# Two cross-attentions: probabilities turned in ten blocks of 128 columns, values in 25 pieces

### Which function is being tuned?

```python
scores = jnp.einsum('bhqd,bhkd->bhqk', Q_, K_) / D_HEAD ** 0.5
if use_causal_mask:
    causal = jnp.tril(jnp.ones((Sq, Sk), dtype=bool))
    scores = jnp.where(causal, scores, jnp.float32(-1000000000.0))
sim = jax.nn.softmax(scores, axis=-1)
att = jnp.einsum('bhqk,bhkd->bhqd', sim, V_)
```

### Which lines change?

The 16 x 77 = 1232 columns of a tile's exponentials are taken as one row and transposed in ten blocks of 128 columns (the last of 80): eight blocks in the first half, two in the second. A head may begin in one block and end in the next, so there are 25 pieces (head, block). Each piece has its own 128 x 32 stationary tile of values that holds zeros in the rows of other heads; a head with two pieces accumulates both. The piece tiles are zeroed by GpSimd and filled by 25 transfers from `v_rows`, where the values now land first. Buffers were laid out anew to make room.

```diff
 
+    FLAT = H * SK
+    BLOCKS = -(-FLAT // P)
+    PIECES = [(h, block_) for h in range(H) for block_ in range(h * SK // P, (h * SK + SK - 1) // P + 1)]
+    BY_COLUMN = [[i for i, (h, _) in enumerate(PIECES) if h % HG == part] for part in range(HG)]
+
...
         e = st.sb("e", [P, ER, H, SK])
-    v = st.sb("v", [SK, B, D])
-    probs_t = st.sb("probs_t", [P, 2, H, P])
+    turned_raw = st.sb("probs_t", [P, 2 * BLOCKS * P + B * len(PIECES) * DH])
+    v = turned_raw[:, 2 * BLOCKS * P:].rearrange("p (b i d) -> p b i d", b=B, d=DH)
+    probs_t = turned_raw[:, 0:2 * BLOCKS * P].rearrange("p (a c q) -> p a c q", a=2, c=BLOCKS)
     z2 = st.sb("z2", [P, 2, D])
+    if enter:
+        v_rows = z2[0:SK, :, :]
     if not enter:
         v_bias = z2[:, 0, :]
-        wk_sb = probs_t[:, :, :, :].rearrange("p a h q -> p (a h q)")[:, 0:KT * D].rearrange("p (k d) -> p k d", k=KT)
-        wv_sb = probs_t[:, :, :, :].rearrange("p a h q -> p (a h q)")[:, KT * D:].rearrange("p (k d) -> p k d", k=KT)
+        wk_sb = turned_raw[:, 0:KT * D].rearrange("p (k d) -> p k d", k=KT)
+        wv_sb = turned_raw[:, KT * D:2 * KT * D].rearrange("p (k d) -> p k d", k=KT)
         wq_raw = e[:, :, :, :].rearrange("p a h k -> p (a h k)")[:, 0:KT * D].rearrange("p (k d) -> p k d", k=KT)
...
         normed = st.sb("normed", [P, 2, D])
+        v_rows = normed[0:SK, :, :]
     if enter:
...
+    SPREAD = {3: range(len(PIECES) // 2), 4: range(len(PIECES) // 2, len(PIECES))} if enter else {2: range(len(PIECES))}
...
+        def spread_values(i):
+            h, block_ = PIECES[i]
+            first, last = max(h * SK, block_ * P), min(h * SK + SK, block_ * P + P)
+            sp.dma_start(v[first - block_ * P:last - block_ * P, :, i, :],
+                         v_rows[first - h * SK:last - h * SK, :, h * DH:h * DH + DH]).then_inc(v_spread, 16)
...
                 load_residual(s + 2)
+            if s in SPREAD:
+                sp.wait_ge(v_done, B)
+                sp.wait_ge(v_zeroed, 1)
+            for i in SPREAD.get(s, ()):
+                spread_values(i)
             if not enter and live(s - TA + 1) and s - TA + 1 >= 2:
...
                 split_x(s + 2)
+            if s == (0 if enter else 1):
+                if not enter:
+                    pool.wait_ge(v_done, B)
+                pool.memset(v[:, :, :, :], 0.0).then_inc(v_zeroed, 1)
             if enter and live(s - TI):
...
             act.wait_ge(turned, 2 * m + half + 1)
-            act.copy(probs_t[0:SK, m % 2, half * 2 * HG:(half + 1) * 2 * HG, :],
-                     tp[0:SK, :, :].rearrange("k b (h q) -> k (b h) q", h=HG)).then_inc(left, 1)
+            if half == 0:
+                act.copy(probs_t[:, m % 2, 0:2 * TT, :],
+                         tp[:, :, :].rearrange("k b (c q) -> k (b c) q", c=TT)).then_inc(left, 1)
+            else:
+                act.copy(probs_t[:, m % 2, 2 * TT:BLOCKS, :],
+                         tp[:, 0, 0:(BLOCKS - 2 * TT) * P].rearrange("k (c q) -> k c q", q=P)).then_inc(left, 1)
 
...
                 dve.wait_ge(v_summed, b + 1)
-                dve.tensor_tensor(v[:, b, :], tp[0:SK, b, :], v_bias[0:SK, :], ALU.add).then_inc(v_done, 1)
+                dve.tensor_tensor(v_rows[:, b, :], tp[0:SK, b, :], v_bias[0:SK, :], ALU.add).then_inc(v_done, 1)
 
...
             wait(pe, left, 2 * m + half)
-            for g in (2 * half, 2 * half + 1):
-                for h in range(HG):
-                    last = pe.transpose(tp[0:SK, g % 2, h * P:h * P + P], e[:, m % ER, g * HG + h, :],
-                                        c["ident"][:, :])
+            for block_ in range(2 * TT) if half == 0 else range(2 * TT, BLOCKS):
+                count = min(P, FLAT - block_ * P)
+                last = pe.transpose(tp[0:count, block_ // TT % 2, block_ % TT * P:block_ % TT * P + P],
+                                    e[:, m % ER].rearrange("p h k -> p (h k)")[:, block_ * P:block_ * P + count],
+                                    c["ident"][:, :])
             last.then_inc(turned, 1)
...
                 wait(pe, att_hi_done, m)
-            for g in range(G):
-                for h in range(HG):
-                    head = g * HG + h
-                    last = pe.matmul(att_p[h * DH:h * DH + DH, g, :], v[:, b, head * DH:head * DH + DH],
-                                     probs_t[0:SK, m % 2, head, :], start=True, stop=True)
+            if m == 0:
+                pe.wait_ge(v_spread, len(PIECES) * 16)
+            for turn_ in range(max(len(own) for own in BY_COLUMN)):
+                for part, own in enumerate(BY_COLUMN):
+                    if turn_ >= len(own):
+                        continue
+                    h, block_ = PIECES[own[turn_]]
+                    count = min(P, FLAT - block_ * P)
+                    last = pe.matmul(att_p[part * DH:part * DH + DH, h // HG, :], v[0:count, b, own[turn_], :],
+                                     probs_t[0:count, m % 2, block_, :], start=(block_ == h * SK // P),
+                                     stop=(block_ == (h * SK + SK - 1) // P))
             last.then_inc(weighed, 1)
...
         def leave_rows(m):

```

More of the change, by code:

```diff
@@ L1446, in stage_attend @@
     v_done = st.sem("v_done")
+    v_zeroed = st.sem("v_zeroed")
+    v_spread = st.sem("v_spread")
     x_hi_done = st.sem("x_hi_done")
```

### What did one profiled run look like?

How to read it: one execution, slowest core, us unless ns; L and a number is a source line. 1 busy time by engine, 2 the same in 40 slices (tenths; PEclk the granted TensorE clock), 3 DMA queues, 4 the chain that set the end, 5 groups by cost and what they waited for, 6 DMA issues and landing times.

```text
span 3606.9 us, 56393 instructions
## 1 busy us (share of the span) xinstructions
PE 3525.6 (98%) x21224; PEld 2607.0 (72%) x21224; DVE 1908.9 (53%) x3933; ACT 1444.6 (40%) x2688; POOL 1195.3 (33%) x921
## 2 busy tenths in 40 slices
PE   8998999999999999999999999999999999999999
PEld 7987888888888864445445445447888878888887
DVE  6996333333322257666666666657777743333332
ACT  5786111111122215555555555554656641111111
POOL 3566200000121114454454454465555460000000
PEclk9999999999999979999999999999999999999999
DMA  3444211111235463313313313222223241100010
GB/s 117 130 129 132 71 48 47 47 48 47 76 135 201 174 187 75 78 45 92 78 45 92 78 45 92 57 71 57 82 71 94 67 135 36 35 35 35 35 45 14
DMA packets 227364, 286.68 MB, mean 79 GB/s; under 512 B 26390, under 2 KB 110102, under 8 KB 227120
## 3 DMA queue, kind: packets, MB, share of 16 engines
q1 hardware_dynamic: 224768, 280.50, 25.9%
q10 hardware_dynamic: 2352, 2.88, 0.3%
HBM read 173.49 MB, written 109.31 MB: 78 GB/s over the span
## 4 chain that ended last, share of the span: by engine, by line
PE 50%; issue 5%; POOL 5%; DVE 3%; ACT 1%; DVEq 0%; POOLq 0%; ACTq 0%
PE b_banks L1163 9%; PE b_banks L1181 8%; PE b_banks L1151 7%; PE b_banks L80 7%; PE b_banks L82 7%; PE b_banks L81 7%; PE b_banks L1190 4%; POOL b_e L1636 1%; DVE b_sa_part_max L1057 1%; POOL b_x_lo L1609 1%; POOL b_res L1618 1%; PE b_banks L1197 1%; POOL b_y L1632 1%; ACT b_sa_pt L1104 0%; DVE b_sa_scrap L1060 0%
## 5 line engine op out<-in xcount | busy, mean ns | idle before, releaser
L1104 ACT ACTIVATE b_sa_pt<-b_banks 128x512 f32<-128x512 f32 (+3 forms) x1280 | 607.8, 537 | 477.8 <-PE b_banks L1163 471.8
L1057 DVE TENSOR_REDUCE b_sa_part_max<-b_banks 128x1 f32<-128x512 f32 x768 | 482.4, 682 | 155.7 <-PE b_banks L1151 155.0
L1163 PE MATMUL b_banks<-early_sa_q,early_sa_k 97*128 97x512 f32 (+3 forms) x1280 | 491.2, 402 | 6.0 <-ACT b_sa_pt L1104 5.6
L1151 PE MATMUL b_banks<-early_sa_k,early_sa_q 96*128 96x512 f32 (+3 forms) x1280 | 476.0, 391 | 12.5 <-DVE b_sa_ones L1043 4.7
L1163 PEld LDWEIGHTS b_banks<-early_sa_q,early_sa_k 97*128 97x128 f32 x1280 | 238.9, 190 | 294.6 <-ACT b_sa_pt L1104 151.9
L1060 DVE CUSTOM_DVE_ANT_0 b_sa_scrap<-b_banks,b_sa_mask_row 128x128 bf16<-128x128 f32 (+3 forms) x512 | 235.1, 486 | 174.2 <-PE b_banks L1151 170.2
L1151 PEld LDWEIGHTS b_banks<-early_sa_k,early_sa_q 96*128 96x128 f32 x1280 | 247.8, 194 | 104.2 <-DVE b_sa_part_max L1057 48.9
L336 ACT ACTIVATE b_ff_act_out<-b_banks,cols 128x512 f32<-128x512 f32 x128 | 88.4, 690 | 567.7 <-PE b_banks L82 567.6
L336 ACT ACTIVATE a_ff_act_out<-a_banks,cols 128x512 f32<-128x512 f32 x128 | 88.3, 690 | 563.3 <-PE a_banks L82 563.3
L342 DVE CAST b_ff_h_hi<-b_ff_act_out 128x512 fp32r<-128x512 f32 x128 | 76.7, 599 | 447.7 <-ACT b_ff_act_out L336 447.7
L1014 POOL TENSOR_TENSOR b_sa_acc<-b_sa_acc,b_sa_pt 128x1024 f32<-128x1024 f32 x128 | 304.1, 2400 | 19.6 <-ACT b_sa_pt L1104 18.9
(11 more groups left out here) (241 smaller groups left out, 7733.4 us busy)
## 6 DMA issues: line engine op xcount, KB each, us to landing
early_sa_k<-qk SPq DMA_DIRECT2D x96, 256.0 KB, 4.2
early_sa_q<-qk SPq DMA_DIRECT2D x93, 256.0 KB, 4.6
a_ff_raw<-norm_t SPq DMA_DIRECT2D x64, 256.0 KB, 5.4
qk<-a_ff_w_hi SPq DMA_DIRECT2D x12, 1024.0 KB, 4.2
qk<-a_ff_w_lo SPq DMA_DIRECT2D x12, 1024.0 KB, 6.5
a_x_raw<-in_x_t SPq DMA_DIRECT2D x32, 256.0 KB, 3.8
a_res<-in_x SPq DMA_DIRECT2D x32, 256.0 KB, 3.8
y_a<-a_normed SPq DMA_DIRECT2D x32, 256.0 KB, 2.1
```

What stands on the lines that cost most here:

```text
L1057: dve.tensor_reduce(found, mp[:, i % MP, 0:width], AX_X, ALU.max).then_inc(item_read, 1)
L1104: act.activation(pt[:, g % PT, h, start:CH], sc[:, (g * HG + h) % SC, start:CH], ACT.Exp, scale=SCALE).then_inc(exp_done, 1)
L1151: pe.matmul(mp[:, i % MP, 0:width], qs[n % QR][0:STACK, h, t * P:t * P + P], ks[u][block_][0:STACK, h, 0:width], start=True, stop=True).th ...
L1163: pe.matmul(sc[:, (g * HG + h) % SC, start:CH], ks[u][k // TT][0:STACK + 1, h, k % TT * P:k % TT * P + P], qs[n % QR][0:STACK + 1, h, star ...
```

### How fast was the old version?

| | before |
|---|---|
| median of 3 runs | 3604.36 us (3603.89 to 3606.05) |
| the profiled execution: its time, its span | 3608.57 us, 3606.9 us |
| mean granted TensorE clock | 0.992 |
| TensorE busy | 3525.6 us (98%) |
| VectorE busy | 1908.9 us (53%) |
| ScalarE busy | 1444.6 us (40%) |
| GpSimd busy | 1195.3 us (33%) |

### Did it help?

About level: a run takes 0.34% more time than it did.

| | before | after |
|---|---|---|
| median (8 runs each) | 3604.88 us | 3617.06 us |
| lowest to highest | 3602.43 to 3607.33 us | 3614.17 to 3619.32 us |
| span of the profiled execution | 3606.9 us | 3614.6 us |
| mean granted TensorE clock | 0.992 | 0.991 |
| weight loads and matmuls, each | 21224 | 21992 |

The kernel became slower: the ratio is 1.0034, with a 95% interval of 1.0024 to 1.0045, or 12.2 us. The profiled execution of the kernel before took 3608.57 us, 3.7 us above the median, so the two profiled spans lie only 7.7 us apart.

The account below looks back on a forecast made before the run. VectorE's chain was taken to pace the first cross-attention, TensorE the second. From 3604.4 us, -11.5 (second attention: -10 wait, -1.5 TensorE), -1 (first) and +5 (fill) gave 3597 us, between 3586 and 3610.

Parts of the forecast that it names:

- Fill, +5 us for the zero fill and the transfers: Pipeline fill, both cross-attentions: zero fill and 25 small transfers per attention precede the first value products; +5 us in all.
- The wait for ScalarE's second copy vanishes, -10 us in the second attention: Second cross-attention: value products' weight loads waited 10.4 us for ScalarE's second copy; smaller and sooner, it ends that: -10 us.
- First attention, -1 us: First cross-attention: weight loads' 19.1 us wait goes too, but VectorE sets the pace with unchanged work: only -1 us.
- TensorE's own work, almost unchanged: Each cross-attention tile: six fewer transposes save 0.65 us, nine more value products add about 0.6 us.
- The -1.5 us: Second cross-attention: TensorE's net saving of 0.05 us a tile over 32 tiles.
- The strongest way to a slower kernel: Value products: pieces accumulating in one column group don't overlap, 0.35 us a turn, +1.5 us a tile; 3627 us.

### Why was the prediction wrong?

The change forecast to end at 3597 us ended at 3617.06. The main cause of the slower kernel is the 25 small transfers in each attention that distribute the values into pieces: with them left out (the products then multiply zeros) the kernel took 3600.81 us, 16.2 us less, and was slightly faster than the kernel before, which took 3607.24 us beside it. They are issued one after another on SyncE's queue, 0.82 us each, 20.5 us for 25, while the pipeline fills. In the second attention the next token tiles' loads stand behind twelve and thirteen of them, so that ScalarE waited 10.9 us for one load; issued 5, 9, 8 and 3 at a time there, they left the kernel at 3607.87 us. In the first attention the first value products waited 4.8 us for the last of them. In both fills TensorE's granted clock was then lower than in the kernel before, and what the waits alone cost was not measured.

- **Fill, +5 us for the zero fill and the transfers: this step failed, by its size.** I counted the transfers as small because they move few bytes, and priced the fill as a whole. No row in the prediction said what one costs the queue that issues it, nor what else waits in that queue. The transfers measured +16.2 us: by the traces 5.7 us up to the end of the first attention and up to 11.6 us from there to the second one's first tile.
- **The wait for ScalarE's second copy vanishes, -10 us in the second attention: this step failed outright.** The copy shrank from 1009 to 366 ns and the wait of the weight loads went only from 10.4 to 9.2 us. It was next to no cost. The kernel before and the changed one show the same 0.32 us from the last matmul ahead of the value products to their start, in TensorE's timelines of the second attention:

```profile
2711.61 0.39 PE L82 MATMUL b_banks<-b_wl_hi,b_att_lo 128*128 128x512 f32 x1
2711.93 1.08 PE L2216 MATMUL b_banks<-b_probs_t,b_v 77*32 77x128 f32 x32
```

```profile
2720.26 0.39 PE L82 MATMUL b_banks<-b_wl_hi,b_att_lo 128*128 128x512 f32 x1
2720.58 1.72 PE L2253 MATMUL b_banks<-b_probs_t 128*32 128x128 f32 x50
```

  A matmul of that form is followed 0.23 us later by the next one, so at most 0.09 us a tile is open there, whoever is waited for. The weight loads' idle time ran beside running matmuls. The matmuls themselves waited for that copy 1.3 us in all in the second attention, by the same view of the kernel before (us, times); I read the wrong row of the two:

```profile
  PE a_banks L2216: 11.2, 30
...
  PE b_banks L2216: 1.3, 2
```

- **First attention, -1 us: too small, because its pace was read wrong.** The forecast held that VectorE alone sets the pace there, though TensorE was the busier of the two in the stretch it read (48.29 against 47.06 of 50 us). With nine products a tile fewer the time from the first tile's second copy to the last tile's fell from 270.8 to 261.1 us (both without the transfers), though VectorE's work was the same. And with the transfers left out the last copy started at 318.8 us, where the kernel before had 324.3: 5.5 us sooner, not 1. The 19.1 us that weight loads waited for the copy did not go (18.8 us without the transfers), nor did the 11.2 us of the matmuls (11.0). Where the 5.5 us come from was not tested; over the last 33 to 35 us up to that copy the granted clock was 0.95 before and 1.00 without the transfers.
- **TensorE's own work, almost unchanged: right.** Six transposes fewer saved 0.66 us a tile, nine products more cost 0.64 (forecast 0.65 and 0.6), and a tile of the second attention takes 13.90 us before and 13.91 after. The -1.5 us that the forecast drew from it rest on rounding: by its own 1.65 us for 25 pieces the saving was 0.01 us a tile, not 0.05.
- **The strongest way to a slower kernel, pieces that don't overlap (0.35 us for each turn of four column groups): not so.** Fifty matmul passes, two for each piece, fill 1.65 us, as the forecast's 0.21 us a turn and 0.17 us of fill gave. The slower kernel came from elsewhere.

With the two failed terms as measured, the sum is 3604.4 - 1.5 + 0 - 1 + 16.2 = 3618 us. That it comes so near to 3617.06 is partly luck: the first attention's gain was larger than the 1 us in it, and the 16.2 us are uncertain by about 2.4.

The Trainium skill, page "Perfetto Trace Analysis", section "DMA Instruction — HWDGE (DVE, Sync)", says that the sequencer is free for its next instruction only once the descriptors have been generated, and that the profiled span of such an instruction ends there. This case's trace agrees: the token tile's load starts right behind the twelfth transfer (2460.74 + 10.33 = 2471.07, load at 2471.11 us), and the next entry of the queue starts at 2471.68 us, 0.05 us after that load's own 0.52 us, although such a load took 2.8 us or more to land.

### What carries over to other kernels?

Price a one-time transfer by the time it holds the queue that issues it and by what stands behind it there, not by its bytes; many small ones belong into the gaps of several steps, so that the loads that the fill needs don't stand behind them. An exchange of work on the engine that sets the pace is worth only its net: 16 to 10 transposes against 16 to 25 products came to nothing. And an idle row of weight loads can be a cost only where the matmul row shows idle time too.

### What did the runs show that was not expected?

- A transfer of two times up to 77 runs of 128 bytes (at most 20 KB) held SyncE's queue 0.82 us, where the 256 KB load of a token tile held it 0.43 us in the fill and 0.67 us in the median of all 30 in the second attention.
- The stall in the first attention came with a lower TensorE clock. The windows of the kernel before and of the changed one (after the window and its length, busy us and instructions of TensorE, its weight loads, VectorE, ScalarE and GpSimd, then granted clock, share of the DMA engines and GB/s):

```profile
50.00:60.00 10.00, 9.30 (x122) 8.65 (x123) 8.49 (x16) 5.98 (x9) 2.03 (x3) 1.00 0.10 29
```

```profile
50.00:60.00 10.00, 8.08 (x84) 7.66 (x85) 3.01 (x4) 0.76 (x2) 0.00 (x0) 0.66 0.30 83
```

  The granted clock was 0.66 instead of 1.00, and the tile's value products after the 4.8 us idle took 3.20 us, where later tiles' took 1.72. Part of the first attention's loss is thus the clock, not the wait alone; the two were not measured apart. In the second attention's fill, from 2460 to 2500 us, the granted clock was 0.84 and then 0.90, and 1.00 both in the kernel before and with the transfers issued 5, 9, 8 and 3 at a time.
